# Cross attention's values multiplied between the last two y matmuls and turned between its scores; the second modulation behind y, made by ScalarE, in a transformer block on eight cores

## The chip, the cores and the metric

The kernel runs on the 8 cores of one Trainium2 chip. Every core computes one tile of 128 query rows and never speaks to another. The time is the device time of the slowest core in microseconds (us). Engines are named as the profile names them: PE is the matrix engine, PEld its weight loads, DVE the vector engine, ACT the activation engine, POOL the general one, SP the one that issues the DMAs.

## The reference, cut to what matters

Batch is 2, rows 512, width D = 128, 16 heads of 64, context of 32 rows. A block of self attention, cross attention and a gated feed-forward stage is followed by a small expert stage; each of the three modulations is a scale and a shift computed from the condition vector `t`:

```python
def adaln(x, t, w, b):
    scale, shift = jnp.split(t @ w + b, 2, axis=-1)
    return layernorm(x) * (1.0 + scale) + shift
h1 = adaln(x, t, norm1_w, norm1_b)
x = mha(h1, h1, attn1_wq, attn1_wk, attn1_wv, attn1_wo, attn1_bo) + x
h2 = adaln(x, t, norm2_w, norm2_b)
x = mha(h2, context, attn2_wq, attn2_wk, attn2_wv, attn2_wo, attn2_bo) + x
h3 = adaln(x, t, norm3_w, norm3_b)
x = glu_ff(h3, ff_w1, ff_b1, ff_w2, ff_b2) + x
```

All of it is fp32. The keys and the values of the cross attention, `ctx @ wk` and `ctx @ wv`, depend on no row of x.

## The kernel before, in words

Every engine has its own stream of instructions, written by hand in order; semaphores tie them together. There is no scheduler: what stands in the code is the order on the engine.

**Self attention.** Heads go in pairs, `PAIRS` = 8. For each pair PE makes scores, ACT takes the exponentials, PE turns the probabilities (`turn_probs`), ACT or DVE copies them back (`read_turned`), PE multiplies them by V (`times_v`), DVE scales the result (`read_o`) and PE adds the pair's share of the output projection to the tile y (`add_y`). Between the turns PE does units of projection work (`BETWEEN_TURNS`). In the last group these are value unit 6, `("C", 0)`, value unit 7 and `("CT", 0)`.

**C and CT.** C multiplies the context by `wk2` and `wv2`: four matmuls of 512 columns, each of which fills 32 of the 128 output rows (L773). DVE copies the bank to `c2` (L528). CT turns `c2` with four transposes of 128x128 (L777), and DVE copies the halves of the heads into `bdK` and `bdV` with four copies (L537). Zeros around them make each a block-diagonal pair of heads.

**From y to the cross attention's scores.** After `times_v(7)`, PE does `add_y(6)`, then `modulation(1)` (four instructions with one column each, L714), then `add_y(7)`. DVE adds the bias to the modulation (L498), then does the statistics of y (L465, L468), centres the rows (L488) and inverts the root that ACT takes (`root`, L359), and `n2` goes to PE to be turned (L860). Meanwhile PE multiplies `bdK` by the query weights: six pairs before the turn of `n2` and two behind it (L914). ACT copies the first eight heads of that product to `A2` (L432), loads the table of Exp (L434), and copies the other eight (L432 again). DVE modulates the turned rows to `h2T` (L503). PE then makes two halves of the cross scores (L928), each of which waits for its half of `A2`.

**The cross attention's end.** DVE takes the row maximum and subtracts it for each half (L629, L631), ACT does Exp (L437), DVE sums and inverts, POOL multiplies the first half by the inverse (L343) and DVE the second (L639). PE meanwhile does `modulation(2)`, the product `B2` of `bdV` with the output weights (L932), and one matmul for the expert stage (L937); then it turns the probabilities (L941) and multiplies them by `B2` (L950). What follows is the third norm, the feed-forward stage and the expert, in a chain that the change does not touch.

Of the kernel before, what the change touches and what calls it, by code (L numbers as in the profile page):

```python
# [16 lines left out]
ALU = mybir.AluOpType  # L17
ACT = mybir.ActivationFunctionType
# [3 lines left out]
P = 128  # L22
# [62 lines left out]
def block_program(nc, a, out):  # L85
    with ExitStack() as ctx:
# [5 lines left out]
        def sb(name, *shape, dt=F32):  # L92
            return ctx.enter_context(nc.sbuf_tensor(name, list(shape), dt))

        def sem(name):
            return ctx.enter_context(nc.semaphore(name))
# [25 lines left out]
        xveps, xrstd = sb("xveps", P, 1), sb("xrstd", P, 1)  # L122
        mod, plus_one = sb("mod", P, 3, 2), sb("plus_one", P, 1)
        n = sb("n", P, QT, D)
# [16 lines left out]

        c2 = sb("c2", P, S)
        bdK, bdV = sb("bdK", P, PAIRS, 2, CTX), sb("bdV", P, PAIRS, 2, CTX)
# [27 lines left out]
        y_ps, a2_ps, b2_ps = s_ps[2], [s_ps[3], t_ps[1]], s_ps[0]  # L171
        sc2_ps = [u_ps, s_ps[1]]

        gate_ps = [t_ps[1], u_ps, s_ps[0], s_ps[0]]
# [12 lines left out]
        const_set, ident_done, zero_set = sem("const_set"), sem("ident_done"), sem("zero_set")  # L187
        mod_ps, mod_set, mod0_set, one_added = sem("mod_ps"), sem("mod_set"), sem("mod0_set"), sem("one_added")
        stat_done, aggr_done, veps_done, rstd_done = sem("stat_done"), sem("aggr_done"), sem("veps_done"), sem("rstd_done")
# [10 lines left out]

        a2_done, a2_read, b2_done, b2_read = sem("a2_done"), sem("a2_read"), sem("b2_done"), sem("b2_read")
        h2_done, sc2_done, max2_done, sub2_done, exp2_done = (sem(v) for v in ("h2_done", "sc2_done", "max2_done", "sub2_done", "exp2_done"))
        sum2_done, inv2_done, out2_done = sem("sum2_done"), sem("inv2_done"), sem("out2_done")
# [23 lines left out]
        def gate_rows(c):  # L227

            return gate_ps[c][:, (c == 3) * P:((c == 3) + 1) * P]

        def v_columns(i):
# [45 lines left out]
        def _(pool):  # L277
# [26 lines left out]
            pool.wait_ge(x_in[0], 16)  # L304
            nc.gpsimd.tensor_scalar(plus_one[:, :], cols[:, R_NORM:R_NORM + 1], 1.0, None, ALU.add).then_inc(one_added, 1)
            power(0, N_X, 2)
# [44 lines left out]
        def _(act):  # L351

            act.wait_ge(const_set, 3)
            nc.scalar.activation(warm[:, 0:1], half[:, 0:1], ACT.Exp)
            def root(k, slot, eps=tiny):

                nc.scalar.activation(warm[:, k:k + 1], tiny[:, :], ACT.Sqrt)  # L357
                act.wait_ge(aggr_done, slot + 1)
                nc.scalar.activation(veps[:, slot:slot + 1], meanvar[:, slot, 1:2], ACT.Sqrt,  # L359
                                     bias=eps[:, :]).then_inc(root_done, 1)  # L360
# [26 lines left out]

            act.wait_ge(mod_ps, 1)
            act.wait_ge(one_added, 1)
            nc.scalar.activation(mod[:, 0, 0:1], mod_bank[0][:, 0:1], ACT.Identity, bias=plus_one[:, :]).then_inc(mod0_set, 1)  # L390
            nc.scalar.activation(mod[:, 0, 1:2], mod_bank[0][:, 1:2], ACT.Identity, bias=cols[:, R_NORM + 1:R_NORM + 2]).then_inc(mod0_set, 1)
            act.wait_ge(mod0_set, 2)
# [34 lines left out]
            read_turned(PAIRS - 1, 0)  # L427

            root(2, N_R1)
            for j in range(2):  # L430
                act.wait_ge(a2_done, j + 1)
                nc.scalar.mul(A2[:, j * 8 * CTX:(j + 1) * 8 * CTX], a2_ps[j][:, 0:8 * CTX], SCALE).then_inc(a2_read, 1)  # L432
                if j == 0:
                    nc.scalar.activation(warm[:, 6:7], half[:, 0:1], ACT.Exp)  # L434
            for j in range(2):
                act.wait_ge(sub2_done, j + 1)
                nc.scalar.activation(e2[:, heads(j), :], e2[:, heads(j), :], ACT.Exp).then_inc(exp2_done, 1)  # L437
            act.wait_ge(b2_done, 1)
            nc.scalar.copy(B2[:, :, :], b2_ps[:, :].rearrange("p (c d) -> p c d", c=4)).then_inc(b2_read, 1)
            act.wait_ge(t2_done[0], 1)  # L440
            nc.scalar.copy(PT2[:, 0:2, :], turned2(0)).then_inc(t2_read[0], 1)
            root(3, N_R2)

# [8 lines left out]


            root(4, N_X1)
            act.wait_ge(std_spread, 1)
# [5 lines left out]
        def _(dve):  # L461
# [33 lines left out]
            def modulation(k):  # L495

                for j in range(2):
                    nc.vector.tensor_scalar(mod[:, k, j:j + 1], mod_bank[k][:, 2 * k + j:2 * k + j + 1],  # L498
                                            cols[:, R_NORM + 2 * k + j:R_NORM + 2 * k + j + 1], 1.0 - j,
                                            ALU.add, ALU.add).then_inc(mod_set, 1)  # L500

# [10 lines left out]
            def read_unit(unit):  # L512
                kind, i = unit
                ps = unit_bank[unit]
                if kind in "QK":
                    dve.wait_ge(unit_hi, splits_before(unit))
                else:
                    dve.wait_ge(unit_done, place(unit))
                if kind == "K":
                    nc.vector.tensor_tensor(Klo[:, i, :], ps[:, :], Khi[:, i, :].bitcast(F32), ALU.subtract).then_inc(unit_read, 1)  # L520
                elif kind == "Q":
                    hi = Qhi[:, 4 * i:4 * i + 4, :].rearrange("p c q -> p (c q)").bitcast(F32)
                    nc.vector.scalar_tensor_tensor(out=Qlo[:, 4 * i:4 * i + 4, :].rearrange("p c q -> p (c q)"), in0=ps[:, :],
                                                   scalar=SCALE, in1=hi, op0=ALU.mult, op1=ALU.subtract).then_inc(unit_read, 1)
                elif kind == "V":
                    nc.vector.tensor_copy(v_columns(i), ps[:, :]).then_inc(unit_read, 1)
                elif kind == "C":
                    nc.vector.tensor_copy(c2[:, :], ps[:, :]).then_inc(unit_read, 1)  # L528
                else:


                    dve.wait_ge(zero_set, 2)
                    v = ps[:, :].rearrange("p (j w g k) -> p w g j k", j=4, w=2, g=2)
                    for w, bd in enumerate((bdK, bdV)):
                        for h in range(2):
                            r = slice(h * DH, (h + 1) * DH)
                            last = nc.vector.tensor_copy(bd[r, :, h, :].rearrange("p (g j) k -> p g j k", g=2), v[r, w])  # L537
                    last.then_inc(unit_read, 1)
# [74 lines left out]

            dve.wait_ge(mod_ps, 2)
            modulation(1)


# [3 lines left out]
            dve.wait_ge(turned, 3)  # L621
            dve.wait_ge(mod_set, 2)
            modulate(h2T[:, :], t_ps[0][:, 0:P], 1, h2_done)


# [29 lines left out]
            dve.wait_ge(turned, 4)  # L655
            dve.wait_ge(mod_set, 4)
            modulate(h3T[:, :], t_ps[0][:, P:2 * P], 2, h3_done)
# [43 lines left out]
        def _(pe):  # L701
# [39 lines left out]
            def queries(i, c):  # L741
# [3 lines left out]
                return mm(unit_bank["Q", i][:, w], wq[:, i, w], h1T[:, 0:P], start=True, stop=True)  # L745

            def do_unit(unit):
                kind, i = unit
# [19 lines left out]
                elif kind == "C":  # L768

                    pe.wait_ge(context_in, 16)  # L770
                    for g in range(4):
                        w = (wk2, wv2)[g // 2][:, (g % 2) * HALF:(g % 2 + 1) * HALF]
                        last = mm(ps[g * CTX:(g + 1) * CTX, :], ctxT, w, start=True, stop=True)  # L773
                else:
                    pe.wait_ge(*was_read(("C", 0)))
                    for j in range(4):
                        last = nc.tensor.transpose(ps[:, j * P:(j + 1) * P], c2[:, j * P:(j + 1) * P], ident[:, :])  # L777
                last.then_inc(unit_done, 1)
# [127 lines left out]
            pe.wait_ge(cross_in, 16)  # L906
            pe.wait_ge(*was_read(("CT", 0)))
            modulation(1).then_inc(mod_ps, 1)
            add_y(PAIRS - 1).then_inc(y_done, 1)

# [14 lines left out]
            for j in range(2):  # L925
                w = slice(j * 8 * CTX, (j + 1) * 8 * CTX)
                pe.wait_ge(a2_read, j + 1)
                mm(sc2_ps[j][:, 0:8 * CTX], h2T[:, :], A2[:, w], start=True, stop=True).then_inc(sc2_done, 1)  # L928

            modulation(2).then_inc(mod_ps, 1)  # L930
            for p in range(PAIRS):
                last = mm(b2_ps[(p % 2) * DH:(p % 2 + 1) * DH, (p // 2) * D:(p // 2 + 1) * D],  # L932
                          bdV[:, p, :, :], outs[:, 1, p, :], start=True, stop=True)
# [9 lines left out]

            pe.wait_ge(mod_set, 4)
            residual(o_ps, r1b, r1b_done)
# [93 lines left out]
```

## Time and profile before

| | |
|---|---|
| median of 3 runs | 71.94 us (71.78 to 72.15) |
| the profiled execution | 72.57 us |
| span of its slowest core, first to last instruction | 70.8 us (cores 68.6 to 70.8) |
| PE busy | 63.7 us, 90% |
| DVE, ACT, POOL busy | 47.3, 42.1, 16.7 us |
| chain that ended last | PE 82%, DVE 11%, issue 2%, ACT 1% |

The execution's own time is 1.8 us more than its slowest core's span. Busy time of PE comes from modelled ends of pipelined matmuls, so where one instruction stands against the next is read from their starts.

### The profile page before, as it was taken

What the parts mean: (1) busy time and instruction counts of PE and PEld (TensorE: products, weight loads), DVE (VectorE), ACT (ScalarE), POOL (GpSimd) and SP (SyncE); (2) the same over time, 40 slices, a digit from 0 to 9 for tenths busy, and PEclk for the clock granted to TensorE, in tenths of its full rate; (3) what the DMA queues carried; (4) which work ended last, traced back from release to release, by engine and by line L of the source; (5) the groups of instructions that cost most, each with busy time, mean ns of one, the idle gap of its engine ahead of it and who ended that gap; (6) DMA issues with size and microseconds to landing.
All of it is one profiled execution on the core that took longest, in us unless ns stands there. A gap on an engine that the chain in (4) does not pass through costs nothing.

```text
span 70.8 us, 1390 instructions; the slowest of 8 cores (68.6 to 70.8 us)
## 1 busy us (share of the span) xinstructions
PE 63.7 (90%) x485; PEld 48.3 (68%) x485; DVE 47.3 (67%) x122; ACT 42.1 (59%) x92; POOL 16.7 (24%) x35
## 2 busy tenths in 40 slices
PE   5999749999999999999999999999989996899900
PEld 2337537667579885887873899999859494795900
DVE  0096496999777847498389557723849968359770
ACT  5200934839788995859646498850492597595110
POOL 4054499999760002000020001000000300003000
PEclk9999999999999999999999999999999999999999
DMA  0798999899999100000000000000000000000001
GB/s 2 177 160 211 301 348 323 291 352 425 404 331 354 49 0 0 0 0 5 14 0 0 0 0 0 9 0 0 0 0 0 0 0 0 9 0 0 0 0 37
DMA packets 2310, 6.73 MB, mean 95 GB/s; under 512 B 256, under 2 KB 768, under 8 KB 2048
## 3 DMA queue, kind: packets, MB, share of 16 engines
q1 hardware_dynamic: 2304, 6.65, 29.5%
q8 instruction: 4, 0.07, 0.4%
q14 instruction: 2, 0.02, 0.1%
HBM read 6.58 MB, written 0.07 MB: 94 GB/s over the span
## 4 chain that ended last, share of the span: by engine, by line
PE 82%; DVE 11%; issue 2%; ACT 1%; DVEq 0%
PE s_ps L793 10%; PE s_ps L709 9%; PE t_ps L817 9%; PE t_ps L840 8%; PE u_ps L738 5%; PE s_ps L840 3%; PE s_ps L851 2%; PE t_ps L738 2%; PE o_ps L714 2%; DVE h1hi L508 2%; PE s_ps L937 1%; PE o_ps L950 1%; PE s_ps L932 1%; PE s_ps L817 1%; PE s_ps L826 1%
## 5 line engine op out<-in xcount | busy, mean ns | idle before, releaser
L378 ACT ACTIVATE prob<-s_ps,negmax 128x512 f32<-128x512 f32 x16 | 11.0, 702 | 4.2 <-DVE negmax L543 4.2
L543 DVE TENSOR_REDUCE negmax<-s_ps 128x1 f32<-128x512 f32 x16 | 10.4, 679 | 1.4 <-PE s_ps L793 1.4
L386 ACT COPY PT<-t_ps 128x512 f32<-128x512 f32 x13 | 7.7, 589 | 2.8 <-PE t_ps L817 2.6
L817 PE MATMUL t_ps<-ident,prob 128*128 128x128 f32 x56 | 8.4, 275 | 0.0
L709 PE MATMUL s_ps<-const-bfloat16-1.0 128*128 128x512 bf16 x18 | 7.3, 559 | 0.8 <-PEq L1028 0.8
L817 PEld LDWEIGHTS t_ps<-ident,prob 128*128 128x128 f32 x56 | 6.5, 140 | 1.9 <-issue 1.1
L337 POOL COPY rsum<-inverse 128x256 f32<-128x256 f32 x4 | 1.6, 398 | 22.9 <-DVE inverse L549 22.9
L840 PE MATMUL t_ps<-PT,V 128*64 128x128 f32 x96 | 5.9, 276 | 0.0
L840 PEld LDWEIGHTS t_ps<-PT,V 128*64 128x64 f32 x96 | 5.2, 137 | 0.7 <-issue 0.7
L520 DVE TENSOR_TENSOR Klo<-u_ps,Khi 128x512 fp32r<-128x512 f32 x5 | 3.5, 692 | 2.4 <-ACT Khi L369 2.4
L709 PEld LDWEIGHTS s_ps<-const-bfloat16-1.0 128*128 128x128 bf16 x18 | 2.3, 132 | 3.8 <-issue 3.8
L357 ACT ACT_TABLE_LOAD x3 | 3.8, 1283 | 0.1
L793 PE MATMUL s_ps<-Khi,Qhi 64*128 64x512 f32 x16 | 3.8, 466 | 0.0
L359 ACT ACTIVATE veps<-meanvar,tiny 128x1 f32<-128x1 f32 x3 | 0.9, 297 | 4.3 <-DVE meanvar L468 4.3
L378 ACT ACTIVATION_READ_ACCUMULATOR prob<-s_ps,negmax 128x1 f32 x16 | 3.4, 214 | 0.0
L369 ACT CAST Khi<-u_ps 128x512 fp32r<-128x512 f32 x5 | 2.9, 588 | 0.5
L343 POOL TENSOR_TENSOR e<-e,i 128x256 f32<-128x256 f32 x1 | 0.6, 616 | 11.0 <-DVE i L636 11.0
L793 PE MATMUL s_ps<-Khi,Qlo 64*128 64x512 f32 x16 | 3.2, 391 | 0.0
L793 PE MATMUL s_ps<-Klo,Qhi 64*128 64x512 f32 x16 | 3.2, 391 | 0.0
L390 ACT ACTIVATE mod<-o_ps,plus_one 128x1 f32<-128x1 f32 x1 | 0.3, 263 | 4.8 <-PE o_ps L714 4.8
L292 POOL TENSOR_TENSOR wklo<-wk,wkhi 128x256 fp32r<-128x256 f32 (+1 forms) x3 | 2.9, 978 | 0.2
L793 PEld LDWEIGHTS s_ps<-Khi,Qhi 64*128 64x128 f32 x16 | 1.5, 183 | 2.0 <-issue 1.9
(219 smaller groups left out, 154.1 us busy)
## 6 DMA issues: line engine op xcount, KB each, us to landing
context<-in_all SPq DMA_DIRECT2D x1, 1040.0 KB, 9.9
outs<-in_all SPq DMA_DIRECT2D x1, 1024.0 KB, 14.3
cross<-in_all SPq DMA_DIRECT2D x1, 768.0 KB, 11.7
ffn<-in_all SPq DMA_DIRECT2D x1, 768.0 KB, 16.2
wq<-in_all SPq DMA_DIRECT2D x2, 256.0 KB, 5.7
wk<-in_all SPq DMA_DIRECT2D x2, 256.0 KB, 6.2
wv<-in_all SPq DMA_DIRECT2D x2, 256.0 KB, 6.5
fw<-in_all SPq DMA_DIRECT2D x1, 512.0 KB, 14.9
```

What stands on the lines that cost most here:

```text
L292: nc.gpsimd.tensor_tensor(lo[:, j, columns], w[:, j, columns], hi[:, j, columns].bitcast(F32), ALU.subtract).then_inc(lo_done, 1)
L357: nc.scalar.activation(warm[:, k:k + 1], tiny[:, :], ACT.Sqrt)
L369: nc.scalar.copy(Khi[:, i, :], ps[:, :]).then_inc(unit_hi, 1)
L378: nc.scalar.activation(prob[:, head % 8, :], s_ps[bank], ACT.Exp, bias=negmax[:, head:head + 1], accum_out=psumr[:, head:head + 1]).then_i ...
L386: nc.scalar.copy(PT[:, slot, :, :], probs_bank(p, h)[:, :].rearrange("p (c q) -> p c q", c=QT)).then_inc(p_read, 1)
L520: nc.vector.tensor_tensor(Klo[:, i, :], ps[:, :], Khi[:, i, :].bitcast(F32), ALU.subtract).then_inc(unit_read, 1)
L543: nc.vector.tensor_reduce(negmax[:, head:head + 1], s_ps[2 * (p % 2) + h], AX_X, ALU.max, negate=True).then_inc(maxed, 1)
L709: mm(bank[:, :], ones[:, 0:P], ones, start=True, stop=True)
L738: return mm(unit_bank["K", i][:, :], (wkhi, wklo, wkhi)[k][:, i // 4, key_columns(i)], (h1hi, h1hi, h1lo)[k][:, :], start=(k == 0), stop=( ...
L793: last = mm(s_ps[2 * (p % 2) + h], q[r, p, :], key[r, p, :], start=(k == 0), stop=(k == 2))
L817: last = nc.tensor.transpose(bank[:, c * P:(c + 1) * P], prob[:, head % 8, c * P:(c + 1) * P], ident[:, :])
L840: last = mm(out_bank(p)[h * DH:(h + 1) * DH, 0:P], V[:, c, (2 * p + h) * DH:(2 * p + h + 1) * DH], PT[:, 2 * (p % 2) + h, c, :], start=(c ...
```

## The change

C now computes the keys alone: four matmuls of 256 columns in place of 512. CT turns two blocks of 128 instead of four, and DVE fills `bdK` alone. The values are computed later: four matmuls of 256 columns (`context_times(wv2, ...)`) stand where `modulation(1)` stood, between `add_y(6)` and `add_y(7)`; DVE copies them behind `h2T`; PE turns them between the two halves of the cross scores; ACT copies them into `bdV`, two copies of 64x256 elements; and PE's `B2` waits for these. `modulation(1)` goes behind `add_y(7)` on PE, and its bias is added by ACT, ahead of the root, where DVE did it ahead of the statistics. The load of the Sqrt table stays where it was in ACT's order (`load_sqrt`). POOL makes two columns of `plus_one` in place of one.

```diff
+        cv_ps, cvT_ps = s_ps[0][:, 0:2 * P], s_ps[0][:, 2 * P:4 * P]
...
-            nc.gpsimd.tensor_scalar(plus_one[:, :], cols[:, R_NORM:R_NORM + 1], 1.0, None, ALU.add).then_inc(one_added, 1)
+            for k in range(2):
+                nc.gpsimd.tensor_scalar(plus_one[:, k:k + 1], cols[:, R_NORM + 2 * k:R_NORM + 2 * k + 1], 1.0, None, ALU.add).then_inc(one_added, 1)
...
+            load_sqrt(2)
+            modulation(1, mod1_set)
             root(2, N_R1)
             for j in range(2):
                 act.wait_ge(a2_done, j + 1)
                 nc.scalar.mul(A2[:, j * 8 * CTX:(j + 1) * 8 * CTX], a2_ps[j][:, 0:8 * CTX], SCALE).then_inc(a2_read, 1)
                 if j == 0:
                     nc.scalar.activation(warm[:, 6:7], half[:, 0:1], ACT.Exp)
+            act.wait_ge(zero_set, 2)
+            act.wait_ge(cvT_done, 1)
+            for h in range(2):
+                nc.scalar.copy(own_half(bdV, h), by_pair(cvT_ps)[h * DH:(h + 1) * DH]).then_inc(cvT_read, 1)
...
-                    nc.vector.tensor_copy(c2[:, :], ps[:, :]).then_inc(unit_read, 1)
+                    nc.vector.tensor_copy(c2[:, 0, :], ps[:, 0:2 * P]).then_inc(unit_read, 1)
...
-            dve.wait_ge(mod_ps, 2)
-            modulation(1)
...
             modulate(h2T[:, :], t_ps[0][:, 0:P], 1, h2_done)
+            dve.wait_ge(cv_done, 1)
+            nc.vector.tensor_copy(c2[:, 1, :], cv_ps).then_inc(cv_read, 1)
...
+            def context_times(w, ps, first, count):
+
+                for g in range(4):
+                    last = mm(ps[g * CTX:(g + 1) * CTX, first:first + count], ctxT,
+                              w[:, g * 2 * P + first:g * 2 * P + first + count], start=True, stop=True)
+                return last
...
+                    last = context_times(wk2, ps, 0, 2 * P)
...
-                    for j in range(4):
-                        last = nc.tensor.transpose(ps[:, j * P:(j + 1) * P], c2[:, j * P:(j + 1) * P], ident[:, :])
+                    for j in range(2):
+                        last = nc.tensor.transpose(ps[:, j * P:(j + 1) * P], c2[:, 0, j * P:(j + 1) * P], ident[:, :])
...
-            modulation(1).then_inc(mod_ps, 1)
-            add_y(PAIRS - 1).then_inc(y_done, 1)
+            context_times(wv2, cv_ps, 0, 2 * P).then_inc(cv_done, 1)
+            add_y(PAIRS - 1).then_inc(y_done, 1)
+            modulation(1).then_inc(mod_ps, 1)
...
                 mm(sc2_ps[j][:, 0:8 * CTX], h2T[:, :], A2[:, w], start=True, stop=True).then_inc(sc2_done, 1)
+                if j == 0:
+                    pe.wait_ge(cv_read, 1)
+                    for k in range(2):
+                        last = nc.tensor.transpose(cvT_ps[:, k * P:(k + 1) * P], c2[:, 1, k * P:(k + 1) * P], ident[:, :])
+                    last.then_inc(cvT_done, 1)
 
             modulation(2).then_inc(mod_ps, 1)
+            pe.wait_ge(cvT_read, 2)
```

On PE, from the end of the self attention to the values' product, these rows stood in the kernel before (`ident,rsum` is the last sum, `PT,V` is `times_v`, `early,cross` is a modulation, `outs,OT` is `add_y`, `bdK,cross` the keys by the query weights, `A,h2T` the cross scores):

```order
L826 MATMUL s_ps<-ident,rsum 128x128 x2
L840 MATMUL s_ps<-PT,V 64x128 x16
L851 MATMUL s_ps<-outs,OT 128x128
L714 MATMUL o_ps<-early,cross 128x1 x2
L851 MATMUL s_ps<-outs,OT 128x128
L914 MATMUL s_ps<-bdK,cross 128x64 x4
L914 MATMUL t_ps<-bdK,cross 128x64 x2
L860 MATMUL t_ps<-ident,n 128x128
L914 MATMUL t_ps<-bdK,cross 128x64 x2
L928 MATMUL u_ps<-A,h2T 128x256
L928 MATMUL s_ps<-A,h2T 128x256
```

The same stretch in the changed kernel:

```order
L852 MATMUL s_ps<-ident,rsum 128x128 x2
L866 MATMUL s_ps<-PT,V 64x128 x16
L877 MATMUL s_ps<-outs,OT 128x128
L771 MATMUL s_ps<-context 32x256 x4
L877 MATMUL s_ps<-outs,OT 128x128
L735 MATMUL o_ps<-early,cross 128x1 x2
L941 MATMUL s_ps<-bdK,cross 128x64 x4
L941 MATMUL t_ps<-bdK,cross 128x64 x2
L886 MATMUL t_ps<-ident,n 128x128
L941 MATMUL t_ps<-bdK,cross 128x64 x2
L955 MATMUL u_ps<-A,h2T 128x256
L959 MATMUL s_ps<-ident,c 128x128 x2
```

The modulation has moved from between the two `add_y` to behind both, ahead of the keys' product; the values' product is between them, and two transposes have come between the cross scores. On ACT, the stretch from the load of Sqrt to the exponentials, in the changed kernel (before, the two `mod` rows and the `bdV` row were not there):

```order
L367 ACT_TABLE_LOAD
L367 ACTIVATE warm<-tiny 128x1
L405 ACTIVATE mod<-o_ps,plus_one 128x1
L405 ACTIVATE mod<-o_ps,early 128x1
L372 ACTIVATE veps<-meanvar,tiny 128x1
L450 ACTIVATE A<-s_ps 128x256
L452 ACT_TABLE_LOAD
L452 ACTIVATE warm<-half 128x1
L450 ACTIVATE A<-t_ps 128x256
L456 COPY bdV<-s_ps 64x8x32 x2
```

The two modulation instructions stand ahead of the root (`veps`) and of everything behind it.

## Rows read from the trace of the kernel before

**Rows 1.** The page: busy time of the engines, share of the span, instructions

```profile
PE 63.7 (90%) x485; PEld 48.3 (68%) x485; DVE 47.3 (67%) x122; ACT 42.1 (59%) x92; POOL 16.7 (24%) x35
```

**Rows 2.** Chain that ended last, in order of time: start us, us, what

```profile
38.04 0.99 PE o_ps L773 x8
...
40.97 0.44 PE o_ps L777 x4
...
48.88 0.42 PE s_ps L851 x2
...
49.68 0.35 DVE mod L498 x2
50.02 0.29 DVE stats L465
...
55.13 1.06 PE s_ps L937 x2
```

**Rows 3.** Timeline around C and CT: start, us, engine, instruction, idle before

```profile
37.66 0.38 PE L817 MATMUL t_ps<-ident,prob 128*128 128x128 f32 x2
...
37.97 0.16 PEld L773 LDWEIGHTS o_ps<-context 128*32 128x32 f32 x8 [0.17 <-issue]
...
38.43 0.61 PE L773 MATMUL o_ps<-context 128*32 128x512 f32 x4
...
38.97 0.44 PE L826 MATMUL s_ps<-ident,rsum 128*128 128x128 f32 x2
...
40.57 0.59 ACT L367 COPY V<-u_ps 128x512 f32<-128x512 f32 x1
...
41.34 1.73 PEld L840 LDWEIGHTS t_ps<-PT,V 128*64 128x64 f32 x32 [0.17 <-issue]
```

**Rows 4.** Timeline from the last two y matmuls to the keys' product

```profile
48.81 0.49 PE L851 MATMUL s_ps<-outs,OT 128*128 128x128 f32 x2
...
49.03 0.53 PEld L714 LDWEIGHTS o_ps<-early,cross 128*128 128x128 f32 x4
49.14 0.51 PE L714 MATMUL o_ps<-early,cross 128*128 128x1 f32 x4
49.47 0.30 PEld L851 LDWEIGHTS s_ps<-outs,OT 128*128 128x128 f32 x2
49.50 0.47 PE L851 MATMUL s_ps<-outs,OT 128*128 128x128 f32 x2
...
49.70 0.97 PEld L914 LDWEIGHTS s_ps<-bdK,cross 128*128 128x128 f32 x8
```

**Rows 5.** Timeline from the root to the turned probabilities

```profile
50.56 0.30 ACT L359 ACTIVATE veps<-meanvar,tiny 128x1 f32<-128x1 f32 x1 [3.65 <-DVE meanvar L468]
...
50.85 0.39 ACT L432 ACTIVATE A<-s_ps 128x256 f32<-128x256 f32 x1
...
51.25 1.28 ACT L434 ACT_TABLE_LOAD   x1
...
52.33 0.70 PE L928 MATMUL u_ps<-A,h2T 128*128 128x256 f32 x2
...
52.65 0.37 ACT L432 ACTIVATE A<-t_ps 128x256 f32<-128x256 f32 x1
...
53.07 0.30 PEld L928 LDWEIGHTS s_ps<-A,h2T 128*128 128x128 f32 x2 [0.44 <-ACT A L432]
...
53.87 0.41 DVE L629 TENSOR_REDUCE m<-s_ps 128x8 f32<-128x256 f32 x1
...
54.04 1.09 PE L932 MATMUL s_ps<-outs,bdV 128*64 128x128 f32 x16
...
56.05 0.54 PEld L941 LDWEIGHTS t_ps<-ident,e 128*128 128x128 f32 x4 [0.69 <-POOL e L343]
```

**Rows 6.** Timeline: ACT's first modulation, early in the program

```profile
7.03 0.26 ACT L390 ACTIVATE mod<-o_ps,plus_one 128x1 f32<-128x1 f32 x1 [4.81 <-PE o_ps L714]
...
7.19 0.26 ACT L391 ACTIVATE mod<-o_ps,early 128x1 f32<-128x1 f32 x1
```

More of the change, by code:

```diff
@@ L122, in block_program @@
         xveps, xrstd = sb("xveps", P, 1), sb("xrstd", P, 1)
-        mod, plus_one = sb("mod", P, 3, 2), sb("plus_one", P, 1)
+        mod, plus_one = sb("mod", P, 3, 2), sb("plus_one", P, 2)
         n = sb("n", P, QT, D)
@@ L139, in block_program @@
         OT = sb("OT", P, PAIRS, P)
-        c2 = sb("c2", P, S)
+        c2 = sb("c2", P, 2, 2 * P)
         bdK, bdV = sb("bdK", P, PAIRS, 2, CTX), sb("bdV", P, PAIRS, 2, CTX)
@@ L187, in block_program @@
         const_set, ident_done, zero_set = sem("const_set"), sem("ident_done"), sem("zero_set")
-        mod_ps, mod_set, mod0_set, one_added = sem("mod_ps"), sem("mod_set"), sem("mod0_set"), sem("one_added")
+        mod_ps, mod0_set, mod1_set, mod2_set, one_added = sem("mod_ps"), sem("mod0_set"), sem("mod1_set"), sem("mod2_set"), sem("one_added")
         stat_done, aggr_done, veps_done, rstd_done = sem("stat_done"), sem("aggr_done"), sem("veps_done"), sem("rstd_done")
@@ L201, in block_program @@
         a2_done, a2_read, b2_done, b2_read = sem("a2_done"), sem("a2_read"), sem("b2_done"), sem("b2_read")
+        cv_done, cv_read, cvT_done, cvT_read = sem("cv_done"), sem("cv_read"), sem("cvT_done"), sem("cvT_read")
         h2_done, sc2_done, max2_done, sub2_done, exp2_done = (sem(v) for v in ("h2_done", "sc2_done", "max2_done", "sub2_done", "exp2_done"))
@@ L229, in gate_rows, with by_pair, own_half @@
             return gate_ps[c][:, (c == 3) * P:((c == 3) + 1) * P]
+        def by_pair(ps):
+            return ps.rearrange("p (j g k) -> p g j k", j=2, g=4)
+        def own_half(bd, h):
+            return bd[h * DH:(h + 1) * DH, :, h, :].rearrange("p (g j) k -> p g j k", g=4)
         def v_columns(i):
@@ L354, in _, with load_sqrt @@
             nc.scalar.activation(warm[:, 0:1], half[:, 0:1], ACT.Exp)
+            def load_sqrt(k):
+                nc.scalar.activation(warm[:, k:k + 1], tiny[:, :], ACT.Sqrt)
             def root(k, slot, eps=tiny):
-                nc.scalar.activation(warm[:, k:k + 1], tiny[:, :], ACT.Sqrt)
                 act.wait_ge(aggr_done, slot + 1)
@@ L386, in read_turned, with modulation @@
                 nc.scalar.copy(PT[:, slot, :, :], probs_bank(p, h)[:, :].rearrange("p (c q) -> p c q", c=QT)).then_inc(p_read, 1)
[L388 to L391, printed above, removed]
+            def modulation(k, done):
+                act.wait_ge(mod_ps, k + 1)
+                act.wait_ge(one_added, k + 1)
+                for j, bias in enumerate((plus_one[:, k:k + 1], cols[:, R_NORM + 2 * k + 1:R_NORM + 2 * k + 2])):
+                    nc.scalar.activation(mod[:, k, j:j + 1], mod_bank[k][:, 2 * k + j:2 * k + j + 1], ACT.Identity, bias=bias).then_inc(done, 1)
+            modulation(0, mod0_set)
             act.wait_ge(mod0_set, 2)
@@ L441, in _ @@
             nc.scalar.copy(PT2[:, 0:2, :], turned2(0)).then_inc(t2_read[0], 1)
+            load_sqrt(3)
             root(3, N_R2)
@@ L451, in _ @@
                                      bias=cols[:, R_FB1 + FFC + c:R_FB1 + FFC + c + 1]).then_inc(gelu_done, 1)
+            load_sqrt(4)
             root(4, N_X1)
@@ L499, in modulation @@
                                             cols[:, R_NORM + 2 * k + j:R_NORM + 2 * k + j + 1], 1.0 - j,
-                                            ALU.add, ALU.add).then_inc(mod_set, 1)
+                                            ALU.add, ALU.add).then_inc(mod2_set, 1)
             def modulate(dst, src, k, done):
@@ L527, in read_unit @@
                 elif kind == "C":
-                    nc.vector.tensor_copy(c2[:, :], ps[:, :]).then_inc(unit_read, 1)
+                    nc.vector.tensor_copy(c2[:, 0, :], ps[:, 0:2 * P]).then_inc(unit_read, 1)
                 else:
                     dve.wait_ge(zero_set, 2)
[L533 to L537, printed above, removed]
+                    for h in range(2):
+                        last = nc.vector.tensor_copy(own_half(bdK, h), by_pair(ps[:, 0:2 * P])[h * DH:(h + 1) * DH])
                     last.then_inc(unit_read, 1)
@@ L621, in _ @@
             dve.wait_ge(turned, 3)
-            dve.wait_ge(mod_set, 2)
+            dve.wait_ge(mod1_set, 2)
             modulate(h2T[:, :], t_ps[0][:, 0:P], 1, h2_done)
+            dve.wait_ge(cv_done, 1)
+            nc.vector.tensor_copy(c2[:, 1, :], cv_ps).then_inc(cv_read, 1)
             for j in range(2):
@@ L655, in _ @@
             dve.wait_ge(turned, 4)
-            dve.wait_ge(mod_set, 4)
+            dve.wait_ge(mod2_set, 2)
             modulate(h3T[:, :], t_ps[0][:, P:2 * P], 2, h3_done)
@@ L770, in do_unit @@
                     pe.wait_ge(context_in, 16)
-                    for g in range(4):
-                        w = (wk2, wv2)[g // 2][:, (g % 2) * HALF:(g % 2 + 1) * HALF]
-                        last = mm(ps[g * CTX:(g + 1) * CTX, :], ctxT, w, start=True, stop=True)
+                    last = context_times(wk2, ps, 0, 2 * P)
                 else:
                     pe.wait_ge(*was_read(("C", 0)))
-                    for j in range(4):
-                        last = nc.tensor.transpose(ps[:, j * P:(j + 1) * P], c2[:, j * P:(j + 1) * P], ident[:, :])
+                    for j in range(2):
+                        last = nc.tensor.transpose(ps[:, j * P:(j + 1) * P], c2[:, 0, j * P:(j + 1) * P], ident[:, :])
                 last.then_inc(unit_done, 1)
@@ L942, in _ @@
                 last.then_inc(t2_done[j], 1)
-            pe.wait_ge(mod_set, 4)
+            pe.wait_ge(mod2_set, 2)
             residual(o_ps, r1b, r1b_done)
```

## The prediction, made before the changed kernel ran

> **What bounds the kernel now.** I read the page first: PE is busy for 63.7 us, 90% of the span, no other engine for more than 68% [rows 1]. A share does not say where an instruction may be taken away for nothing, so the chain of waits comes next. Around C and CT it runs through PE alone: C holds 0.99 us of it, CT 0.44 us [rows 2]. From there to y it stays on PE, with the two instructions of `add_y(6)` at 48.88 us [rows 2] and the modulation's four behind them [rows 4]. There it leaves PE: DVE adds the modulation's bias (0.35 us from 49.68) and then does the statistics, from 50.02 us [rows 2]. Behind y the chain is short steps handed between DVE, PE and ACT, and two parallel branches meet in it, which I read from the timeline [rows 5]. So an instruction removed ahead of y pays in full as long as PE has work at hand, and one that is added between y and the softmax costs only if it delays the branch that ends last.
>
> **Part 1: C and CT halved.** PE's two passes over C start at 37.97 and 38.43 us, and the next instruction at 38.97 [rows 3]. Of the last turn ahead of it the last two transposes start within 37.66 to 37.77 (0.38 us together, of which the last lasts 0.27), and at one each 0.11 us (0.44 us for four, rows 2) the weight load of C could have come at 37.88; it came at 37.97. So 0.09 us is lost ahead of C. The slot is two passes of some 0.43 us and 0.15 us around them. With 256 columns each pass loses half: 2 x 0.21 = 0.43 us saved, and the 0.15 stays. Halving the whole slot instead would save 0.50 us. CT has two transposes less, half of 0.44: 0.22 us [rows 2]. Together 0.65 us.
>
> Can PE use it? `times_v(4)` waits for ACT's copy of value unit 7, which runs from 40.57 us for 0.59 us, thus to 41.16; the weight load stood at 41.34 [rows 3]. C's saving brings the copy forward by 0.43 us, to 40.73, but PE by 0.65, to 40.69. Add some 0.03 us for the semaphore, and PE stands for 0.06 us. All later waits up to y are longer behind their producer, and DVE loses 0.27 us in the copy of C and two copies of `bdV` besides, so nothing new should end last there. **Saved ahead of y: 0.59 us** (0.57 to 0.65).
>
> **Part 2: the values' product between the two `add_y`.** Out goes the modulation, whose four weight loads start at 49.03 and the next load of `add_y(7)` at 49.47: 0.44 us [rows 4]. In comes a C of 256 columns. The second instruction of `add_y(6)` starts at 49.02 (48.81 + 0.49 less its own 0.28), so the array is free at 49.13; then 0.09 us lost ahead, 2 x 0.21 us of passes and 0.15 us of what is around them, all as in part 1: the weight load of `add_y(7)` comes at 49.80. That is **0.33 us later** than 49.47. Taken as half of C's 0.99 us without the loss ahead it would be 0.16 us (49.13 + 0.50 = 49.63 against 49.47), which is the low bound; the high one is 0.36. `add_y(7)` then takes 0.49 us from its first load, as `add_y(6)` does at 48.81 [rows 4], and as it does now from 49.47 to 49.97. DVE is free from its own bias step, but began the statistics at 50.02 with y there at about 50.00: at most 0.02 us comes back.
>
> A change of the array's tile is what the 0.17 us of idle before C's load and before `times_v` look like [rows 3]. The Trainium skill, "TensorEngine Tiling (Array Packing)", section Key Properties, says that changing the tiling mode drains TensorE; the trace agrees by these two rows. It speaks against putting a 128x32 product between two 128x128 ones on the chain. By that rule the slot costs the 0.24 us around its passes that the rows show for C; without a drain the sum below would be 0.24 us less, -0.10.
>
> **Part 3: the modulation behind y, on PE.** Count from L, the first weight load of `add_y(7)` (49.47 before). The keys' product began its loads at 49.70, L + 0.23 [rows 4]; four more loads of 0.11 us stand ahead of it now, so all of it is 0.44 us later. What waits for it? The turn of `n2` does not: it waited 0.4 us for DVE. `A2` does. ACT copied its first half at 50.85 us, loaded the table of Exp from 51.25 for 1.28 us and copied the second half at 52.65, to 53.02; PE's second half of the scores stood 0.44 us for that and began at 53.07 [rows 5]. The eight loads of the first four pairs run from 49.70 for 0.97 us [rows 4], the last from about 50.5, and its matmul ends some 0.3 us on, at 50.8, right before ACT's copy at 50.85; so a delay of 0.44 goes straight through: copy 51.29, table 51.69, second copy 53.09, **second scores 53.51**. DVE's maximum of the second half began at 53.87, when the first half's work on DVE ended; the scores were there 0.74 us after their start (the first: 52.33 to DVE's 53.07), at 53.81. Now they are there at 54.25: 0.38 us later. DVE and POOL carry this to the turned probabilities. PE itself is 0.44 us late from the second scores on, through `modulation(2)`, `B2` and L937, which ended its slot as POOL's result came: the load at 56.05 stood behind both [rows 2, 5]. So the turns are **0.42 us later**, between 0.38 and 0.44, with this added to what L is late.
>
> **Part 4: ACT's modulation ahead of the root.** The four PE instructions end 0.62 us behind their first load [rows 4], at L + 0.22 + 0.62, and ACT starts at L + 0.87. Its two instructions were 0.16 us apart early in the program, 0.26 us each [rows 6]. The root stood at 50.56, L + 1.09; now L + 1.19 at the earliest, L + 1.29 if the second has to end. So `n2`, `h2T` and the first scores are 0.10 to 0.20 us late. The first scores come to DVE at 53.17 to 53.27 and its two steps (0.42 us each) are over by 54.15, ahead of 54.25: hidden by part 3. Were part 3 not there, this would be the cost.
>
> **Part 5: values copied, turned, copied.** DVE's copy of 256 columns (some 0.41 us, as its step on 128x256, rows 5) begins behind `h2T`, at 52.4 (52.33 + 0.10), and ends at 52.8; the first scores come at 53.17: hidden. Two transposes on PE, 0.22 us, from 52.9, lie in the wait that ends at 53.51: hidden. ACT's two copies begin at 53.46, behind the second half of `A2`; at 0.37 to 0.39 us each, as for 128x256 [rows 5], they end at 54.2 to 54.25. `B2` began its product at 54.04 [rows 5], now at 54.48: hidden by 0.2 us. Exp of the first half is put off from 54.09 to 54.25 and over by 54.7; its sum on DVE comes only at 55.04. POOL's extra column of one lies ahead of a wait for DVE: nothing.
>
> **The sum**, against this execution: -0.59 + 0.33 + 0.42 - 0.02 = +0.14 us, 72.57 to 72.71. The profiled execution is 0.63 us above the median of 71.94, which I take to be the same for both kernels: 72.1 us. Less than 0.5% either way, 0.36 us, is about what a measurement of this kernel cannot tell from no change.
>
> **The rivals.**
> First, the late `A2` does not count (the drain around a tile is partly hidden, or the first half's copy does not wait for all four pairs): -0.65 + 0.16 + 0.10 for the root alone = -0.39 us, 71.55. For it: L937 and POOL's step are both close, and part 2's size rests on one C. Against it: the second scores waited for ACT in the trace, with 1.28 us of table load behind the copy. Chance 0.2, of which 0.15 passes the 0.36 us.
> Second, slower: the copies into `bdV` decide. They write and read 32-element runs, which no ACT row shows. At 0.59 us each, ACT's price for 512 columns [rows 3], they end at 54.64, and `B2` begins at 54.69 in place of 54.48; PE, already the latest of the branches, gives the turns 0.2 us more: +0.35 us, 72.3; with the root at its worst and the saving at 0.57, 72.35. It decides from about 0.48 us a copy on. Chance 0.22, of which 0.2 passes 0.36 us together with other waits that I don't see.
> Third, the saving is not there at all because PE's rate around C is set by what waits behind it (ACT's exponentials, the sums): +0.73 us, 72.7. Against it: no wait of PE stands between 38.97 and 48.81 but the two 0.17 us at tile changes. Chance 0.04.
> Forecast as above: 0.54.
>
> **How the numbers follow.** 72.1 us is the likeliest. The first rival reaches to 71.55 and the second to 72.35; a measured median may be off by 0.1: the range is 71.6 to 72.5. Faster by over 0.5%: 0.16. Slower by over 0.5%: 0.23. Within: 0.61.
>
> **What the profile after would show.** C and CT 0.56 and 0.22 us in the chain; `times_v(4)` some 0.6 us earlier; `add_y(7)` near 49.2 us on the same core, y's statistics 0.27 us earlier, at 49.75; then ACT's root 1.2 us behind L; the second scores' load waiting for ACT's `A2` and 0.7 rather than 0.44 us or more behind the first; the turned probabilities 0.1 to 0.2 us later than 56.05. Wrong would be: `add_y(7)` less than 0.2 us late for its slot, the second scores not waiting for ACT, `B2` waiting for `bdV`, or a PE wait between C and y.

## The result and the profile after

| | before | after |
|---|---|---|
| median | 72.22 us (22 runs, 71.61 to 73.22) | 72.63 us (22 runs, 72.11 to 73.83) |
| ratio | | 1.0049, 95% interval 1.0027 to 1.0071 |
| span of the slowest core in the profile | 70.8 us | 70.8 us |
| chain that ended last | PE 82%, DVE 11%, ACT 1% | PE 83%, DVE 7%, ACT 5% |

The change made the kernel about 0.35 us slower by the ratio (0.2 to 0.5 us by the interval); the two medians are 0.41 us apart. The ratio leaves out executions in the chip's slower state, such as the two longest of the changed kernel (73.46 and 73.83 us). The 0.49% is just under the 0.5% that I called undecidable, the outcome to which I had given 0.61, but with 22 runs each the interval leaves no change out. The forecast was 72.1 us in a range of 71.6 to 72.5: the measured median lies outside. Part of that is the scale: the kernel before, at 71.94 in three runs, has a median of 72.22 in twenty-two. The rest is a change twice the size I gave it.

The two spans are equal, so how can one be slower? Because a span holds the opening of the program, which differs from core to core. In the profile before, C begins between 35.9 and 38.0 us on the eight cores, in the one after between 36.8 and 37.8. The first input is not what sets them apart: DVE begins on it at 3.05 us on core 0 and at 3.04 on core 2, and yet C begins at 35.94 and 37.81. The chain before, of core 0 and then of core 2, shows the thirteen opening matmuls on a constant, in which PE waits for no input (start us, us, what):

```profile
0.76 4.30 PE s_ps L709 x13
```

```profile
0.76 5.70 PE s_ps L709 x13
```

That is 1.40 of the 1.87 us. On core 2 the matmuls come 0.43 us apart to the end, on core 0 the last five loads take 0.98 us together; the granted clock is given as 1.00 for both. What sets the rest, and why core 0 is faster there, stays open. From C on nothing waits for a DMA, and the chain from the start of C to the start of the last step (`result`) is the same on every core to 0.03 us. That stretch is the meter for all that follows. Chain that ended last, after, the two ends of it (start us, us, what):

```profile
37.78 0.57 PE o_ps L771 x8
...
68.49 0.35 DVE result L718
```

30.71 us. Before it was 68.45 - 38.04 = 30.41 us. **The change costs 0.30 us in this stretch**, and the timed ratio agrees within its interval. (The chain sets C's start 0.07 us behind its first weight load. Below, where a row is counted "from C", it is counted from that load.)

Where it went, in the timeline after (columns as in [rows 3]; line numbers are those of the changed kernel, and core 6 stands for core 5). First the answer to [rows 3], C, CT and the first `times_v`:

```profile
37.71 0.16 PEld L771 LDWEIGHTS o_ps<-context 128*32 128x32 f32 x8 [0.17 <-issue]
...
38.28 0.44 PE L852 MATMUL s_ps<-ident,rsum 128*128 128x128 f32 x2
...
39.89 0.59 ACT L380 COPY V<-u_ps 128x512 f32<-128x512 f32 x1
...
40.59 1.75 PEld L866 LDWEIGHTS t_ps<-PT,V 128*64 128x64 f32 x32 [0.32 <-issue]
```

C's slot is 38.28 - 37.71 = 0.57 us (1.00 before): the 0.43 us are there. But `times_v(4)` begins 2.88 us behind C where it was 3.37: 0.49 us are saved there, not 0.65. Its idle time has grown from 0.17 to 0.32 us. The row names no releaser; ACT's copy, for which it must wait, ends at 40.48. Then the answer to [rows 4], the values' slot:

```profile
48.09 0.49 PE L877 MATMUL s_ps<-outs,OT 128*128 128x128 f32 x2
...
48.51 0.16 PEld L771 LDWEIGHTS s_ps<-context 128*32 128x32 f32 x8
...
49.08 0.30 PEld L877 LDWEIGHTS s_ps<-outs,OT 128*128 128x128 f32 x2 [0.41 <-issue]
...
49.29 0.53 PEld L735 LDWEIGHTS o_ps<-early,cross 128*128 128x128 f32 x4
...
49.74 0.97 PEld L941 LDWEIGHTS s_ps<-bdK,cross 128*128 128x128 f32 x8
```

From the first load of `add_y(6)` to that of `add_y(7)` are 0.99 us, 0.66 before. At 49.08 the kernel is still 0.13 us ahead of the one before, counted from C (11.37 against 11.50 us). Then the tail, the answer to [rows 5]:

```profile
49.95 0.26 ACT L405 ACTIVATE mod<-o_ps,plus_one 128x1 f32<-128x1 f32 x1 [3.76 <-PE o_ps L735]
...
50.25 0.29 ACT L372 ACTIVATE veps<-meanvar,tiny 128x1 f32<-128x1 f32 x1
...
50.89 0.38 ACT L450 ACTIVATE A<-s_ps 128x256 f32<-128x256 f32 x1 [0.35 <-PE s_ps L941]
...
51.29 1.28 ACT L452 ACT_TABLE_LOAD   x1
...
52.70 0.37 ACT L450 ACTIVATE A<-t_ps 128x256 f32<-128x256 f32 x1
...
53.03 0.76 ACT L456 COPY bdV<-s_ps 64x256 f32<-64x256 f32 x2
53.11 0.30 PEld L955 LDWEIGHTS s_ps<-A,h2T 128*128 128x128 f32 x2 [0.42 <-ACT A L450]
...
53.85 0.42 DVE L650 TENSOR_REDUCE m<-s_ps 128x8 f32<-128x256 f32 x1 [0.21 <-PE s_ps L955]
...
54.08 0.85 PEld L965 LDWEIGHTS s_ps<-outs,bdV 128*64 128x64 f32 x16
...
55.91 0.42 DVE L660 TENSOR_TENSOR e<-e,i 128x256 f32<-128x256 f32 x1
56.05 0.54 PEld L974 LDWEIGHTS t_ps<-ident,e 128*128 128x128 f32 x4 [0.65 <-POOL e L354]
```

Count from the load of `add_y(7)`, 49.08 after and 49.47 before. ACT's first `A2` copy, which now waits for PE, comes 1.81 us behind it (1.38 before); the second scores 4.03 (3.60), still waiting for ACT; DVE's maximum 4.77 (4.40), with a wait of its own; the turn of the first half's probabilities 6.97 (6.58). DVE's last step on the second half (L660; L639 before, first line below) ends 7.25 us behind it (6.88), so the half that ends last is 0.37 us late. From there to the end the rows are those of before but for one, the very last root. Before, and after:

```profile
55.92 0.43 DVE L639 TENSOR_TENSOR e<-e,i 128x256 f32<-128x256 f32 x1
...
67.92 0.30 ACT L359 ACTIVATE veps<-meanvar,eps 128x1 f32<-128x1 f32 x1 [2.24 <-DVE meanvar L468]
```

```profile
67.69 0.18 DVE L492 BATCH_NORM_AGGREGATE meanvar<-stats 128x2 f32<-128x6 f32 x1
...
67.97 0.29 ACT L372 ACTIVATE veps<-meanvar,eps 128x1 f32<-128x1 f32 x1 [2.40 <-DVE meanvar L492]
```

The row it waits for began at 67.70 before and at 67.69 after, yet the root begins 0.05 us later. That is an edit that I had read over, in the change and in its description: `load_sqrt` was taken out of `root` and is called for three roots of four, so the last root has lost the small Sqrt instruction ahead of it.

### The profile page after: what moved, and what is told of

It reads as the page before. It is cut to its first block, busy times and chain, and to the rows that moved or that the text cites. A ratio compares the mean times of both kernels' runs of the same rounds, so it can differ in the third digit from the quotient of the medians.

```text
span 70.8 us, 1409 instructions; the slowest of 8 cores (69.8 to 70.8 us)
## 1 busy us (share of the span) xinstructions
PE 63.9 (90%) x492; PEld 48.6 (69%) x493; DVE 46.0 (65%) x119; ACT 42.9 (61%) x95; POOL 17.1 (24%) x36
## 3 DMA queue, kind: packets, MB, share of 16 engines
HBM read 6.58 MB, written 0.07 MB: 94 GB/s over the span
## 4 chain that ended last, share of the span: by engine, by line
PE 83%; DVE 7%; ACT 5%; issue 2%; DVEq 0%; ACTq 0%
PE s_ps L819 10%; PE t_ps L843 9%; PE s_ps L730 9%; PE t_ps L866 8%; PE u_ps L759 5%; PE s_ps L877 3%; PE s_ps L866 3%; PE t_ps L759 2%; ACT L452 2%; PE o_ps L735 2%; PE s_ps L970 1%; PE o_ps L983 1%; DVE h1hi L532 1%; PE s_ps L965 1%; PE s_ps L843 1%
## 5 line engine op out<-in xcount | busy, mean ns | idle before, releaser
L579 DVE TENSOR_TENSOR OT<-t_ps,rows 128x128 f32<-128x128 f32 x6 | 1.8, 292 | 2.5 <-PE t_ps L866 2.5
```

## The experiments

Every run is read by the same meter, start of C to start of the last step, which agreed to 0.03 us among the eight cores of each. It comes from one execution of each kernel. Only the last three of the table (all_three, mod_behind_four and values_stay) were also timed in twelve runs each; for the others the comparison rests on the meter alone.

| run | expected, us | measured, us | against before |
|---|---|---|---|
| the kernel before | | 30.41 | |
| the changed kernel | 30.55 | 30.71 | +0.30 |
| mod_only | 30.6 | 30.65 | +0.24 |
| values_only | 30.78 | 30.78 | +0.37 |
| double_values | 31.14 | 31.14 | +0.73 |
| sqrt_warm | 30.66 | 30.65 | +0.24 |
| sums_behind_ct | 30.54 | 30.54 | +0.13 |
| mod_behind_six | 30.44 | 30.62 | +0.21 |
| all_three | 30.22 | 30.38 | -0.03 |
| mod_behind_four | 30.22 to 30.27 | 30.11 | -0.30 |
| values_stay | 30.21 | 30.25 | -0.16 |

**One part alone: the modulation.** From the kernel before, with ACT's bias as in the change:

```diff
-            modulation(1).then_inc(mod_ps, 1)
             add_y(PAIRS - 1).then_inc(y_done, 1)
+            modulation(1).then_inc(mod_ps, 1)
```

> The kernel before with one part of the change: the second modulation behind y on PE and its bias on ACT; the values stay in C and CT. Meter: from the start of C to the end of the last instruction, which is 30.76 us in the kernel before and 31.06 in the changed one on every core (start of the last step 30.41 and 30.71). My theory: add_y(7) comes 0.2 us earlier (the 0.44 of the modulation are gone, but it must then wait for DVE's scaling of pair 7, over at 49.22), and the tail behind it is 0.39 longer, since ACT's first A2 copy and the Exp table load behind it are late: 30.6 to the start of the last step. Rival, that the late A2 is hidden: 30.2.

Measured 30.65. The load of `add_y(6)` is at 48.19 here. Of the 0.44 us that are gone ahead of y only 0.13 come back (48.72 - 48.19 = 0.53 us from load to load, 0.66 before), since PE waits for DVE:

```profile
48.31 0.29 DVE L564 TENSOR_TENSOR OT<-s_ps,rows 128x128 f32<-128x128 f32 x1 [0.58 <-PE s_ps L844]
...
48.72 0.30 PEld L855 LDWEIGHTS s_ps<-outs,OT 128*128 128x128 f32 x2 [0.23 <-issue]
...
50.53 0.38 ACT L438 ACTIVATE A<-s_ps 128x256 f32<-128x256 f32 x1 [0.35 <-PE s_ps L918]
...
52.75 0.30 PEld L932 LDWEIGHTS s_ps<-A,h2T 128*128 128x128 f32 x2 [0.80 <-ACT A L438]
```

The second scores come 52.75 - 48.72 = 4.03 us behind `add_y(7)`, exactly as in the changed kernel, though no values are copied or turned here. ACT's first copy waits 0.35 us for the keys' product on PE, as there, so it is the modulation's place on PE and not ACT's bias. The tail's loss is the modulation's place, not the values' chain.

**The other part alone: the values.** From the changed kernel, the modulation back ahead of `add_y(7)`, on DVE:

```diff
             context_times(wv2, cv_ps, 0, 2 * P).then_inc(cv_done, 1)
+            modulation(1).then_inc(mod_ps, 1)
             add_y(PAIRS - 1).then_inc(y_done, 1)
-            modulation(1).then_inc(mod_ps, 1)
```

> The changed kernel with the second modulation back where it was, between the values' product and add_y(7), its bias on DVE. My theory: y 0.44 us later than in the changed kernel, the tail behind it 0.39 shorter: 30.78 from C's start to the start of the last step, against 30.71 in the changed kernel. Rival, that the order of the modulation and the keys does not matter: 31.15. If most of the change's loss were the values' product: this one would stay near 30.7 and mod_only near 30.4.

Measured 30.78: the place of the modulation matters. With it back, the second scores are 3.60 us behind `add_y(7)` again:

```profile
49.77 0.30 PEld L878 LDWEIGHTS s_ps<-outs,OT 128*128 128x128 f32 x2
...
53.37 0.30 PEld L956 LDWEIGHTS s_ps<-A,h2T 128*128 128x128 f32 x2
```

**The values' product twice.**

```diff
+            context_times(wv2, cv_ps, 0, 2 * P)
             context_times(wv2, cv_ps, 0, 2 * P).then_inc(cv_done, 1)
```

> The changed kernel with the values' product between the two add_y made twice into the same place. My theory: the second one costs its two passes alone, 0.43 us, because the 0.24 us around them are paid at the change of the array's tile and not per product: slot of 1.00 us in place of 0.57, 31.14 to the last step's start. Rival, each product pays its own 0.15 or 0.24: 31.3 to 31.4.

Measured 31.13 to 31.16, 0.43 us more: the passes alone.

```profile
48.34 0.59 PEld L771 LDWEIGHTS s_ps<-context 128*32 128x32 f32 x16
...
49.34 0.30 PEld L877 LDWEIGHTS s_ps<-outs,OT 128*128 128x128 f32 x2 [0.41 <-issue]
```

The slot is 1.00 us here and 0.57 with one product. The other 0.24 us of the slot are paid once, with two products as with one. This is what part 2 of the prediction took from C. The rule of the Trainium skill, "TensorEngine Tiling (Array Packing)", section Key Properties, that a change of the tiling mode drains TensorE, fits: a second product in the same mode pays nothing of it. That the change of the tile is the cause is argued; no run separates it from whatever else happens once at the two ends of the slot.

**The last root's warming instruction.**

```diff
             act.wait_ge(eps4_done, 1)
+            load_sqrt(5)
             root(5, N_Z, eps4)
```

> The changed kernel with one small ACT instruction more, the warming Sqrt ahead of the very last root, which the kernel before had and which the change drops. My theory: it takes the wait for the sum of epsilon away from the root, so that the root has one wait left: the root 0.05 us earlier, 30.66 to the last step's start. Rival, the warming instruction is idle work: 30.71.

Measured 30.65: an instruction more, 0.06 us less. With it the root begins at 67.75 us, 0.22 behind the start of DVE's step (67.53); without it 0.28:

```profile
67.53 0.18 DVE L493 BATCH_NORM_AGGREGATE meanvar<-stats 128x2 f32<-128x6 f32 x1
...
67.75 0.29 ACT L372 ACTIVATE veps<-meanvar,eps 128x1 f32<-128x1 f32 x1 [2.24 <-DVE meanvar L493]
```

**More work of PE between value unit 7 and `times_v(4)`.** In the last group:

```diff
-                    if k == 2:
+                    if k == 2 and g < 3:
                         spread_sums(g - 1)
...
+                if g == 3:
+                    spread_sums(g - 1)
                 for p in (2 * g - 2, 2 * g - 1):
                     times_v(p)
```

> The changed kernel with PE's two transposes of the third group's sums moved from ahead of the turn of pair 5 to behind CT, so that 0.22 us more work of PE lies between value unit 7 and times_v(4). My theory: times_v(4) waited for ACT's copy of value unit 7; now it finds it done, starts 0.15 to 0.2 us earlier, and 30.54 to the last step's start remain of 30.71. Rival, the 0.13 us that I missed were lost elsewhere: 30.71.

Measured 30.54, 0.17 us less with the same instructions. C's load stood at 37.58 here:

```profile
39.55 0.59 ACT L380 COPY V<-u_ps 128x512 f32<-128x512 f32 x1
...
40.31 1.73 PEld L866 LDWEIGHTS t_ps<-PT,V 128*64 128x64 f32 x32 [0.17 <-issue]
```

2.73 us from C, 0.64 less than before: the whole saving that I counted (0.65), and the idle time is back at 0.17. The copy is over at 40.14 and PE no longer comes too early for it.

**The modulation in PE's wait for `n2`.** PE does it behind six pairs of the keys' product, DVE adds the bias ahead of `h2T`:

```diff
-            modulation(1).then_inc(mod_ps, 1)
...
+            modulation(1).then_inc(mod_ps, 1)
             turn(n2[:, :], t_ps[0][:, 0:P], QT + 1).then_inc(turned, 1)
...
+            dve.wait_ge(mod_ps, 2)
+            modulation(1, mod1_set)
             dve.wait_ge(turned, 3)
```

> The changed kernel with the second modulation behind the first six pairs of the keys' product on PE, in PE's wait for n2, and its bias on DVE ahead of h2T. My theory: A2's first half is no longer late, the second scores begin as far behind add_y(7) as in the kernel before; DVE's bias (0.35 us) makes h2T 0.15 later: 30.44 to the last step's start (30.71 in the changed kernel). Rival, that the tail's 0.39 comes from the copies and turns of the values: 30.7 or more.

Measured 30.62, a miss: 0.09 us of the 0.27. `A2` was on time, but something else was late:

```profile
49.02 0.30 PEld L878 LDWEIGHTS s_ps<-outs,OT 128*128 128x128 f32 x2 [0.41 <-issue]
...
51.23 0.34 DVE L521 TENSOR_SCALAR mod<-o_ps,early 128x1 f32<-128x1 f32 x2
51.69 0.41 DVE L526 TENSOR_SCALAR h2T<-t_ps,mod 128x128 f32<-128x128 f32 x1
...
53.16 0.76 ACT L455 COPY bdV<-s_ps 64x256 f32<-64x256 f32 x2 [0.60 <-PE s_ps L960]
...
53.97 0.85 PEld L966 LDWEIGHTS s_ps<-outs,bdV 128*64 128x64 f32 x16 [0.21 <-ACT bdV L455]
```

`h2T` is 2.67 us behind `add_y(7)`, 2.40 before: the bias stands behind `r1b` and takes longer than I allowed. That accounts for the tail's 0.28 us: the first scores' load comes 3.13 us behind `add_y(7)` (2.86 before), POOL's step 6.19 (5.92) and the turns 6.86 (6.58), still waiting for POOL. The values' chain starts from `h2T` too, so `B2` now waits for the copies into `bdV`; these rows do not show that its wait cost anything.

**The three edits together.**

> The changed kernel with the three edits of the runs sqrt_warm, sums_behind_ct and mod_behind_six together. My theory adds them: 30.71 - 0.05 - 0.17 - 0.27 = 30.22 to the last step's start, 0.19 us less than the kernel before: 0.3% faster, ratio 0.997. Rival, they hide one another: 30.4, no change.

Measured 30.38. The gains add (0.06 + 0.17 + 0.09 = 0.32 against 0.33); my sum, made before mod_behind_six was known, was wrong by what that one missed. Ratio to the kernel before 0.9996 (0.9957 to 1.0034).

**The modulation where nobody waits.** The three edits, but PE does the modulation behind the first four pairs, DVE the bias right behind `n2`, and `r1b` goes behind the copy of the values:

```diff
                 if p == 3:
                     last.then_inc(a2_done, 1)
+                    modulation(1).then_inc(mod_ps, 1)
...
             nc.vector.tensor_copy(c2[:, 1, :], cv_ps).then_inc(cv_read, 1)
+            nc.vector.tensor_tensor(r1b[:, :], y_ps[:, 0:D], spread[:, V_BO2, :], ALU.add).then_inc(r1b_done, 1)
```

> The run all_three, with the second modulation one step further forward: behind the first four pairs of the keys' product on PE, its bias on DVE right behind n2, and DVE's residual row r1b moved behind the copy of the values. In mod_behind_six h2T was 0.27 us late, since DVE's bias stood behind r1b, and B2 waited 0.21 us for ACT's copies into bdV. My theory: h2T is on time again, A2 too, and what is left of the tail's loss is B2 waiting for bdV, some 0.13 us: 30.22 to 30.27 from C's start to the last step's start (30.38 in all_three, 30.41 in the kernel before), ratio 0.998. Rival, the values' chain (DVE copy, turn, ACT copies) keeps the tail at 0.28: 30.38.

Measured 30.11, 0.30 us less than the kernel before and 0.60 less than the changed one (0.23 of it from the last root and the sums, the rest from the modulation's place and DVE's order); timed, the ratio to before is 0.9965 (0.9931 to 0.9998). The tail loses nothing:

```profile
48.52 0.30 PEld L881 LDWEIGHTS s_ps<-outs,OT 128*128 128x128 f32 x2 [0.41 <-issue]
...
50.91 0.41 DVE L528 TENSOR_SCALAR h2T<-t_ps,mod 128x128 f32<-128x128 f32 x1 [0.18 <-PE t_ps L890]
...
53.19 0.85 PEld L971 LDWEIGHTS s_ps<-outs,bdV 128*64 128x64 f32 x16
...
55.09 0.54 PEld L980 LDWEIGHTS t_ps<-ident,e 128*128 128x128 f32 x4 [0.58 <-POOL e L354]
```

`h2T` 2.39 us behind `add_y(7)`, the turns 6.57 (6.58 before), and `B2` does not wait for `bdV`: the 0.13 us that I still expected there do not exist once `h2T` is on time.

**The same place for the modulation, without the values' move.** From the kernel before, with DVE's bias right behind `n2` and `r1b` behind `h2T`:

```diff
-            modulation(1).then_inc(mod_ps, 1)
             add_y(PAIRS - 1).then_inc(y_done, 1)
...
                 if p == 3:
                     last.then_inc(a2_done, 1)
+                    modulation(1).then_inc(mod_ps, 1)
```

> The kernel before with one thing moved: the second modulation behind the first four pairs of the keys' product, its bias on DVE right behind n2, r1b behind h2T; the values stay in C and CT and are not made behind y. My theory: add_y(7) is 0.20 us earlier as in mod_only (it waits for DVE's scaling), and nothing in the tail is later, since neither A2 nor h2T nor bdV is: 30.41 - 0.20 = 30.21 to the last step's start, ratio 0.997. Rival, the modulation must cost its 0.44 us somewhere behind y: 30.4 or more.

Measured 30.25, 0.16 us less than before; timed, 0.998 (0.9955 to 1.0006), which by itself is no proof. `add_y(7)` is 0.14 us earlier, not 0.20, for the same wait for DVE as in mod_only. mod_behind_four is another 0.14 us less (30.11): that is what the values' move, with the sums behind CT, is worth once the modulation is out of the way.

## Why the prediction was wrong, by its own steps

The step that failed is the first: the saving ahead of y was put at 0.59 us and was 0.46, because the wait at `times_v(4)` was priced too low. A second term, the last root's 0.06 us, was left out. The sign of the sum was right, and the late `A2` and the values' slot cost what was forecast; but the size was 0.14 us where the meter has 0.30, and the time of 72.1 us rested on a median of three runs that was 0.28 us low against twenty-two. Either alone would have left the result in the range; together they did not. I should have seen that three runs between 71.78 and 72.15 fix no median to 0.1 us, as I wrote.

- **Part 1, the saving ahead of y: wrong in size.** 0.65 us were taken out, as worked out; 0.59 were said to stay, and 0.46 did (`add_y(6)` 10.38 us behind C, 10.84 before). I had named the right wait, ACT's copy of value unit 7, and priced the way from its end to PE at 0.03 us. It was 0.11 (40.48 to 40.59), and the tile's change, which I took to run while PE waits, seems to come behind it: of the 0.65, 0.16 were lost at the first load of `times_v(4)` and another 0.03 by `add_y(6)`, 0.19 in all and not 0.06. sums_behind_ct gave 0.17 back by putting work in the gap. A wait of PE between C and y was one of my own signs of being wrong, and it showed. Behind it, up to `add_y(6)`, no idle time of PE is longer than the 0.17 us it was (three such in the trace before, ahead of 41.34, 43.23 and 46.91 us, where I had counted two).
- **Part 2, the values' slot: right.** 0.33 us, as taken, and double_values shows that the 0.24 us around the passes are paid once per slot. DVE's statistics began 0.02 us sooner behind `add_y(7)`, as bounded, but the sum should not have taken these off: behind y the branch through `A2` ends last, and it does not start from the statistics. Without them the forecast is +0.16 us.
- **Part 3, the modulation ahead of the keys: right.** The late `A2`: the first copy 1.81 us behind `add_y(7)`, the second scores 4.03 (I had 53.51 - 49.47 = 4.04), the maximum 0.37 late (0.38). The turns were 0.39 late against 0.42 taken, within the 0.38 to 0.44, and DVE's last step on the second half 0.37: the branch through DVE and POOL set them, not PE's own 0.43. mod_only shows the same 4.03 without any values' move, values_only the 3.60 of before with it: shown, not argued.
- **Part 4, ACT's bias: right in kind, too dear.** The root is 1.17 us behind the load (1.09 before, 1.19 to 1.29 forecast), and its 0.08 us are hidden: the first scores come 2.94 us behind `add_y(7)` (2.86 before), and DVE still waits 0.21 us for the second.
- **Part 5, the values' chain: right.** The two copies into `bdV` take 0.76 us together, 0.38 each as taken from `A2`; `B2` begins without waiting. The second rival, for which they would have to take 0.48 us each, is excluded in this kernel. How near the wait was shows in mod_behind_six: with `h2T` 0.27 us late, `B2` did wait 0.21 us.
- **A step that was missing.** The diff takes a small instruction from the last root; I gave it no term. 0.06 us by sqrt_warm.

The sum with the measured terms, the tail by the half that ends last: -0.46 + 0.33 + 0.37 + 0.06 = 0.30. The first rival (no late `A2`) and the third (no saving at all) are both excluded by these rows.

The change as made spends some 0.38 us of tail to take a step of 0.44 off the chain. The same step costs nothing between the first half of the keys' product and the second, since ACT has its input by then, DVE, with `r1b` moved, stands idle behind `n2`, and PE would wait for `n2` anyway.

## What to carry to other kernels

When work is moved behind the point that everyone waits for, ask of each queue what stands behind the moved instruction there: here ACT's copy and its 1.28 us table load hung on the keys' product, so the modulation's 0.44 us ahead of it went straight into the second scores, and four pairs further back in the same queue the modulation was free. A gap that a removed instruction leaves is only worth what the next producer allows; of CT's 0.22 us only 0.06 was left at the next step, because of a copy that had been ready just in time, and moving other work into the gap brought the rest back. Where the opening of a program moves spans by 2 us from core to core, measure from a fixed point behind it: the same stretch agreed to 0.03 us among the cores, and showed differences that took tens of timed runs otherwise.

## What the runs showed that I had not expected

- An ACT instruction that waits for two producers began 0.05 us later than the same one with an instruction between its two waits, though one of the two had long been done (its `eps4` came from POOL over 3 us before). Adding a useless Sqrt ahead of it shortened the kernel by 0.06 us. That the second wait itself takes this time is what I infer; no run separates it from other effects of the extra instruction.
- From the end of a producer to PE's next weight load it took 0.05 us for `A2` and `h2T`, but 0.11 for the copy of value unit 7 and, in mod_only, 0.12 for DVE's scaling ahead of `add_y(7)`. The first of these two comes with a change of tile and several waits, the second with neither. Why they are twice as long stays open.
